# A pairwise-interaction recommender on one core: product tiles of four pairs by half features, half of them added up by DMA

**Trace summary.** One profiled execution on the slowest core, in us unless ns is written; L12 is line 12 of the kernel. 1 busy time (PEld: TensorE's weight loads), 2 busy tenths in 40 slices (PEclk: granted clock), 3 DMA queues, 4 the chain that ended last, 5 costly groups with the idle time before them and its releaser, 6 DMA issues.

```text
span 1331.8 us, 16649 instructions
## 1 busy us (share of the span) xinstructions
PE 1284.0 (96%) x6864; PEld 456.6 (34%) x6864; DVE 902.3 (68%) x783; ACT 166.2 (12%) x217; POOL 604.7 (45%) x646
## 2 busy tenths in 40 slices
PE   0699999999999999999999999999999999999999
PEld 0233333333333333333343333333334333333333
DVE  0377777777527788778715878877761777888870
ACT  0111102001111101000121110100121110100101
POOL 7777777777777771666622660466500000000000
PEclk9899999999999999999999999999999999999999
DMA  5122222222212221222201221222210111111100
GB/s 170 42 60 74 75 74 74 74 60 75 59 43 74 75 74 55 70 71 72 66 14 42 79 63 49 61 70 71 70 32 16 49 48 48 48 48 48 33 0 1
DMA packets 37795, 77.34 MB, mean 58 GB/s; under 512 B 14404, under 2 KB 14404, under 8 KB 37576
## 3 DMA queue, kind: packets, MB, share of 16 engines
q1 hardware_dynamic: 17232, 55.26, 13.0%
q0 software_dynamic: 20480, 21.01, 6.9%
q10 hardware_dynamic: 8, 0.01, 0.0%
HBM read 76.22 MB, written 0.01 MB: 57 GB/s over the span
## 4 chain that ended last, share of the span: by engine, by line
PE 93%; POOL 4%; issue 1%; DMA 0%; ACT 0%
PE t_ps L351 50%; PE z_ps L365 27%; PE t_ps L378 6%; POOL rows L211 4%; PE x_ps L331 3%; PE t_ps L390 2%; PE t_ps L345 1%; PE t_ps L346 1%; PE t_ps L381 1%; PE t_ps L352 1%; PE t_ps L398 1%; DMA rows<-tbl,ids_sb 0%; DMA ids_sb<-ids 0%; ACT z_last L249 0%; ACT y_sb L265 0%
## 5 line engine op out<-in xcount | busy, mean ns | idle before, releaser
L314 DVE TENSOR_TENSOR product<-t_ps,q 128x1024 f32<-128x1024 f32 x760 | 878.9, 1216 | 297.8 <-PE t_ps L352 297.8
L211 POOL DMA_INDIRECT rows<-tbl,ids_sb x640 | 604.1, 944 | 355.9 <-issue 185.6
L352 PE MATMUL t_ps<-q,w 64*128 64x512 f32 x1520 | 713.6, 608 | 0.0
L351 PE MATMUL t_ps<-q,w 64*128 64x512 f32 x1520 | 713.0, 607 | 0.0
L351 PEld LDWEIGHTS t_ps<-q,w 64*128 64x128 f32 x1520 | 262.7, 187 | 395.1 <-DVE product L314 199.9
L365 PE MATMUL z_ps<-product,ones 128*32 128x512 f32 x3120 | 378.3, 599 | 0.0
L352 PEld LDWEIGHTS t_ps<-q,w 64*128 64x128 f32 x1520 | 262.7, 187 | 0.0
L365 PEld LDWEIGHTS z_ps<-product,ones 128*32 128x32 f32 x3120 | 82.0, 109 | 267.7 <-DVE product L314 143.4
L231 ACT COPY q<-x_ps 128x512 f32<-128x512 f32 x80 | 46.8, 585 | 662.1 <-PE x_ps L331 662.1
L331 PE MATMUL x_ps<-ident,rows 128*128 128x128 f32 x320 | 54.6, 295 | 44.8 <-DMA rows<-tbl,ids_sb 44.8
L314 DVE TENSOR_TENSOR product<-t_ps,own_q 128x1024 f32<-128x1024 f32 x20 | 24.5, 1224 | 93.7 <-PE t_ps L346 93.3
(11 more groups left out here) (21 smaller groups left out, 89.6 us busy)
## 6 DMA issues: line engine op xcount, KB each, us to landing
w<-w_steps SPq DMA_DIRECT2D x100, 512.0 KB, 3.4
rows<-tbl,ids_sb POOLq DMA_INDIRECT x640, 2.4
w_sb<-w SPq DMA_DIRECT2D x1, 1792.0 KB, 10.7
w_sb<-w SPq DMA_DIRECT2D x1, 512.0 KB, 11.3
ids_sb<-ids SPq DMA_DIRECT2D x1, 240.0 KB, 8.9
z_last<-dense_t SPq DMA_DIRECT2D x1, 128.0 KB, 8.7
ids_sb<-ids SPq DMA_DIRECT2D x1, 80.0 KB, 2.1
y<-y_sb ACTq DMA_DIRECT2D x4, 2.0 KB
```

The lines of the kernel that those rows point to most:

```text
L211: nc.gpsimd.indirect_dma_start(rows[:, s, t, h * E:(h + 1) * E], None, tables[2 * k + h], bass.IndirectOffsetOnAxis(idx, axis=0)).then_inc ...
L314: nc.vector.tensor_tensor(product[:, i % R_SLOTS, :, :], t_ps[:, SLOT_OF[c, n] % T_SLOTS, :, :], by, ALU.mult)\
L351: nc.tensor.matmul(out[:, 0, :], ws[0:64, 0:P], x[0:64], start=True, stop=True)
L352: last = nc.tensor.matmul(out[:, 1, :], ws[64:128, 0:P], x[64:128], start=True, stop=True)
```

**Starting point.**

| | before |
|---|---|
| time, median of 3 runs | 1333.7 us |
| the profiled execution, its own time | 1333.64 us |
| its span in the profile | 1331.8 us |
| TensorE matmul busy | 1284.0 us (96%) |
| VectorE busy | 902.3 us (68%) |
| ScalarE busy | 166.2 us (12%) |
| GpSimd busy | 604.7 us (45%) |
| TensorE waiting for looked-up rows | 44.8 us, 6 times |
| chain that ended last, by engine | PE 93%, POOL 4% |
| mean granted TensorE clock | 0.997 of full speed |

**Reference program.**

```python
def _L0_rec_ref(inputs, param):            # inputs (B, 40, 64), param (64, 780, 64)
    p = inputs[:, rowidx]                  # field i of each pair
    q = inputs[:, colidx]                  # field j of each pair
    out = jnp.einsum('bie,fie,bif->bi', p, param, q)
    return out[:, None, :]

e = jnp.stack([tbl_0[ids[:, 0]], ..., tbl_39[ids[:, 39]]], axis=1)
z = _L0_rec_ref(e, L0_rec_param).reshape(2048, -1)
h = jnp.concatenate([z, dense_ctx], axis=1)
h = jnp.maximum(h @ W_top1 + b_top1, 0.0)      # 796 -> 512
h = jnp.maximum(h @ W_top2 + b_top2, 0.0)      # 512 -> 256
y = h @ W_top3                                 # 256 -> 1
```

**Change tried.** A tile of products now holds four pairs in strips of 32 features, for each of two first fields: a "half" step computes half of the features of eight pairs, and the other half is the next step, so a unit of two steps stands for eight pairs. Pairs within a group of four fields keep the old forms (a "pair" step, an "own" step). There are still 195 steps a chunk, in 105 units. ScalarE lays out the half features of the second fields (`q_half`, 8 copies for each group of four fields). The first half's products go to `product`, the second half's to `product_y`. For half units with an even number (in the first chunk only from the sixth group of fields on), an adding DMA that GpSimd issues puts `product_y` onto `product`, and TensorE sums one tile; for the others TensorE sums both. Sums are done for four units at a time, six steps later. GpSimd issues the later lookups and the adding DMAs in one order, with one or two lookups a unit. The lists of slots shrink or grow as shown.

```diff
-STEPS = []
-for _k in range(KP):
-    STEPS += [(_k, m) for m in range(_k)]
-    if _k % 4 == 3:
-        STEPS.append((_k, None))
-NS = len(STEPS)
-FIRST = [STEPS.index((k, 0)) if k else 0 for k in range(KP)]
-OWN = [STEPS.index((4 * d + 3, None)) for d in range(KP // 4)]
-GROUP, LAG = 4, 2
-ZT = 64
-NZ = -(-2 * NS // ZT)
...
+STEPS, UNITS, FIRST = [], [], []
+for _d in range(QUADS):
+    FIRST.append(len(STEPS))
+    for _m in range(2 * _d):
+        UNITS.append((len(STEPS), len(STEPS) + 1))
+        STEPS += [("half", _d, _m, 0), ("half", _d, _m, 1)]
+    UNITS.append((len(STEPS),))
+    STEPS.append(("pair", _d, 2 * _d))
+    if _d % 2 == 1:
+        UNITS.append((len(STEPS),))
+        STEPS.append(("own", _d))
+NS, NU = len(STEPS), len(UNITS)
+UNIT_OF = [u for u, steps in enumerate(UNITS) for _ in steps]
...
+GROUP, LAG = 4, 6
+GROUPS = [range(u, u + GROUP) for u in range(0, NU - 1, GROUP)]
+GROUPS[-1] = range(GROUPS[-1].start, NU)
+NG = len(GROUPS)
+GROUP_OF = [g for g, units in enumerate(GROUPS) for _ in units]
+BLOCK = 4
+NZ = -(-NG // BLOCK)
...
-G_SLOTS, W_SLOTS, T_SLOTS, R_SLOTS = 10, 4, 3, 8
-TWICE = 12
+G_SLOTS, W_SLOTS, T_SLOTS, R_SLOTS, Y_SLOTS, QH_SLOTS = 10, 3, 3, 10, 5, 3
+TWICE = 8
...
+def pairs_of(u, h):
+    step = STEPS[UNITS[u][0]]
+    if step[0] == "half":
+        return [(2 * step[2] + h, 4 * step[1] + a) for a in range(4)]
+    if step[0] == "pair":
+        return [(2 * step[2] + h, 4 * step[1] + 2 + a) for a in range(2)]
+    a = 2 * step[1] - 2 + 2 * h
+    return [(2 * a + 2, 2 * a + 3), (2 * a, 2 * a + 1)]
...
+Z_PLACE, Z_ROWS = {}, {}
+for _u in range(NU):
+    for _h in range(2):
+        _blk = GROUP_OF[_u] // BLOCK
+        _nth = 2 * (_u - GROUPS[_blk * BLOCK].start) + _h
+        _at = (_blk, _nth % (3 if _blk == NZ - 1 else 4))
+        Z_PLACE[_u, _h] = _at + (Z_ROWS.get(_at, 0),)
+        Z_ROWS[_at] = Z_ROWS.get(_at, 0) + len(pairs_of(_u, _h))
+def by_dma(c, u):
+    return len(UNITS[u]) == 2 and u % 2 == 0 and (c > 0 or STEPS[UNITS[u][0]][1] >= 5)
...
+Y_SLOT, Y_BEFORE, Y_READS = {}, {}, {}
+def _second_halves():
+    users, reads = [], [0] * Y_SLOTS
+    for c in range(CHUNKS):
+        for u in range(NU):
+            if len(UNITS[u]) == 2:
+                s = len(users) % Y_SLOTS
+                Y_SLOT[c, u] = s
+                Y_BEFORE[c, u] = users[-Y_SLOTS] if len(users) >= Y_SLOTS else None
+                users.append((c, u))
+                if by_dma(c, u):
+                    reads[s] += 1
+                Y_READS[c, u] = reads[s]
...
+    for c in range(CHUNKS):
+        for u in range(NU):
+            for _ in range(2 if c > 0 or u > 24 else 1):
+                if waiting and turned[waiting[0][0] * KP + waiting[0][1] - G_SLOTS] < c * NU + u:
+                    LOOKUPS.setdefault((c, u), []).append(waiting.pop(0))
...
+            def add_halves(c, u):
+                s = Y_SLOT[c, u]
+                pool.wait_ge(product_ready, c * NS + UNITS[u][1] + 1)
+                pool.dma_start(product[:, (c * NU + u) % R_SLOTS, :, :], product_y[:, s, :, :], accum_op=ALU.add)\
+                    .then_inc(halves_added[s], 16)
...
             for c in range(CHUNKS):
-                if c == 1:
-                    pool.wait_ge(more_ids_in, 16)
-                for k in range(KP):
-                    lookup(c, k)
+                for u in range(NU):
+                    if by_dma(c, u):
+                        add_halves(c, u)
+                    for row in LOOKUPS.get((c, u), []):
+                        lookup(*row)
...
+            def lay_halves(c, d):
+                i = c * (QUADS - 1) + d - 1
+                act.wait_ge(q_ready, c * KP + 2 * d + 2)
+                if i >= QH_SLOTS:
+                    pc, pd = divmod(i - QH_SLOTS, QUADS - 1)
+                    act.wait_ge(product_ready, pc * NS + FIRST[pd + 1] + 4 * (pd + 1))
+                for a in range(4):
+                    field = q[64 * (a % 2):64 * (a % 2) + 64, q_place(c, 2 * d + a // 2), :]
+                    for s in range(2):
+                        last = nc.scalar.copy(q_half[EH * a:EH * a + EH, i % QH_SLOTS, s, :],
+                                              field[EH * s:EH * s + EH, :])
+                last.then_inc(halves_ready, 1)
...
+                act.wait_ge(product_ready, (c + 1) * NS + OWN[0] + 1 if c + 1 < CHUNKS else CHUNKS * NS)
...
+            def product_slot(c, n):
+                u = UNIT_OF[n]
+                i = c * NU + u
+                if n == UNITS[u][0]:
+                    if i >= R_SLOTS:
+                        pc, pu = divmod(i - R_SLOTS, NU)
+                        dve.wait_ge(summed, pc * NG + GROUP_OF[pu] + 1)
+                    return product[:, i % R_SLOTS, :, :]
+                s = Y_SLOT[c, u]
+                if Y_BEFORE[c, u]:
+                    pc, pu = Y_BEFORE[c, u]
+                    if by_dma(pc, pu):
+                        dve.wait_ge(halves_added[s], 16 * Y_READS[pc, pu])
+                    else:
+                        dve.wait_ge(summed, pc * NG + GROUP_OF[pu] + 1)
+                return product_y[:, s, :, :]
...
                 for n in range(NS):
-                    i = c * NS + n
-                    k, m = STEPS[n]
-                    if i >= R_SLOTS:
-                        dve.wait_ge(summed, i - R_SLOTS + 1)
-                    dve.wait_ge(t_ready, i + 1)
-                    at = q_place(c, k)
-                    by = own_q[:, :, :] if m is None else q[:, at:at + 1, :].to_broadcast([P, 2, B])
-                    nc.vector.tensor_tensor(product[:, i % R_SLOTS, :, :],
-                                            t_ps[:, SLOT_OF[c, n] % T_SLOTS, :, :], by, ALU.mult)\
+                    step = STEPS[n]
+                    out = product_slot(c, n)
+                    dve.wait_ge(t_ready, c * NS + n + 1)
+                    if step[0] == "half":
+                        i = c * (QUADS - 1) + step[1] - 1
+                        if n == FIRST[step[1]]:
+                            dve.wait_ge(halves_ready, i + 1)
+                        by = q_half[:, i % QH_SLOTS, step[3]:step[3] + 1, :].to_broadcast([P, 2, B])
+                    elif step[0] == "pair":
+                        at = q_place(c, 2 * step[1] + 1)
+                        by = q[:, at:at + 1, :].to_broadcast([P, 2, B])
+                    else:
+                        by = own_q[:, :, :]
+                    nc.vector.tensor_tensor(out, t_ps[:, SLOT_OF[c, n] % T_SLOTS, :, :], by, ALU.mult)\
                       .then_inc(product_ready, 1)
...
-            def sum_features(c, first):
-                for n in range(first, min(first + GROUP, NS)):
-                    i = c * NS + n
-                    pe.wait_ge(product_ready, i + 1)
-                    for h in range(2):
-                        blk, grp, s = z_place(2 * n + h)
-                        if 2 * n + h == blk * ZT and c + blk > 0:
-                            pe.wait_ge(z_ready, c * NZ + blk)
-                        width = 3 if blk == NZ - 1 else 4
-                        in_group = min(ZT, 2 * NS - blk * ZT) // width
-                        last = nc.tensor.matmul(z_ps[32 * grp:32 * grp + 32, :], ones[:, 30 - 2 * s:62 - 2 * s],
-                                                product[:, i % R_SLOTS, h, :],
-                                                start=(s == 0), stop=(s == in_group - 1))
-                    last.then_inc(summed, 1)
+            def sum_features(c, g):
+                blk, nth = divmod(g, BLOCK)
+                if nth == 0 and c + blk > 0:
+                    pe.wait_ge(z_ready, c * NZ + blk)
+                summands = []
+                for u in GROUPS[g]:
+                    summands += [(u, h, product[:, (c * NU + u) % R_SLOTS, h, :]) for h in range(2)]
+                for u in GROUPS[g]:
+                    if by_dma(c, u):
+                        pe.wait_ge(halves_added[Y_SLOT[c, u]], 16 * Y_READS[c, u])
+                    else:
+                        pe.wait_ge(product_ready, c * NS + UNITS[u][-1] + 1)
+                        if len(UNITS[u]) == 2:
+                            summands += [(u, h, product_y[:, Y_SLOT[c, u], h, :]) for h in range(2)]
+                ends = {Z_PLACE[u, h][1]: i for i, (u, h, _) in enumerate(summands)}
+                begun = set()
+                for i, (u, h, tile) in enumerate(summands):
+                    _, grp, r = Z_PLACE[u, h]
+                    weights = ones4[:, 28 - r:60 - r] if len(pairs_of(u, h)) == 4 else ones2[:, 30 - r:62 - r]
+                    last = nc.tensor.matmul(z_ps[32 * grp:32 * grp + 32, :], weights, tile,
+                                            start=(nth == 0 and grp not in begun),
+                                            stop=((nth == BLOCK - 1 or g == NG - 1) and ends[grp] == i))
+                    begun.add(grp)
+                last.then_inc(summed, 1)
...
                 for n in range(NS):
-                    if c > 0 and n == 2:
```

(171 more changed lines are left out.)

59 lines of the change are left out of this document (29 added, 30 removed).

**Outcome.** Change in run time: +7.2%.

The changed kernel takes 1429.1 us (median of 3 runs, 1428.98 to 1429.92) against 1333.7 us: a ratio of 1.0717, 95% interval 1.0693 to 1.0741. The profiled execution has a span of 1427.1 us.

A forecast was written before the change was run, and what follows sets the result against it. The prediction took TensorE to bound the kernel. To the time before, 1333.7 us, it added 35 us for longer bursts and about 15 us for the start, summing to 1384 us; it predicted 1385 us, range 1308 to 1465.

The forecast's parts named there:

- fewer summing matmuls would save nothing: TensorE's sums: matmuls fall from 390 to about 300 a chunk, but rounds stay at some 97 against 97.5.
- VectorE would hold TensorE in the longer bursts: Eight steps without a sum between: VectorE's pace holds TensorE from the sixth, giving 11.5 us, 35 us in all.
- turn: TensorE's change between multiply and sum: about 0.35 us per group less, so 10.7 us for eight steps against 10.98.
- the start would cost about 15 us: At the start, waiting for four fields to be looked up and laid out costs about 15 us.
- The sum of 1384 us: Whole kernel: 35 us for the longer bursts and about 15 us for the start, giving 1384 us.
- The fear that adding doubles the DMA's time: Adding DMA: if adding doubles a plain DMA's 3.4 us for 512 KB, sums wait and 1450 us or more is possible.
- the adds could be the whole loss: Adding DMAs and GpSimd: if adds land late or GpSimd falls behind, sums wait; 1450 us or more is possible.
- The way to the other side, about 1310 us: VectorE catches up inside longer sums, adds land in time, only saved turns count: near 1310 us; faster by over 0.2%: 0.25.

**Why the prediction was right, and where its sum fell short.**

The main cause: the sums did not get shorter although they have fewer matmuls, so nothing paid for what the change adds, and GpSimd, whose lookups and adds go out in one order, has a limit about as high as TensorE's; each hides what lifting the other would give. The runs show it: with the tiles shared out evenly over the four strips the kernel took 1403.5 us, with half of GpSimd's later lookups left out 1407.8 us, with both 1349.7 us, against 1429.1 us with the change and 1333.7 us before. The two together save 79.4 us, as much as 83% of the loss of 95.4 us.

Not all of the 79.4 us is loss that the change brought. Count in rounds, the time of one summing matmul in the busiest of the four strips (0.86 us): a chunk had 98 before, has 100 after the change (101 in the first chunk), and 82 with the tiles shared out. So nine rounds more over the four chunks, about 8 us, are loss; the rest of what the sharing saves is the gain that the change was made for and did not get. What else made the kernel slower is, as an estimate, 15 us at the start, 21 us for GpSimd (the run with fewer lookups), 45 us for VectorE's pace (0.70 us for each group of eight steps, with the prediction's 16 groups a chunk) and 6 us at the end; these parts overlap and were not all run by themselves.

**That fewer summing matmuls would save nothing: right.** The prediction counted about 97 rounds a chunk against 97.5, because the tiles summed in two pieces all lie in strips 2 and 3. Counted from the code it is 100 against 98. The records (two to a matmul) show it: eight records of second halves take 1.89 us, as long as sixteen of first halves, and 1.04 us once they are spread over four strips. Summing matmuls fell from 3120 records to 2440, their busy time rose from 378 to 392 us.

**That VectorE would hold TensorE in the longer bursts: right, a little too small.** In the change eight steps run between two sums (a burst), before it four. The prediction said 11.5 us for eight steps against 10.98; it was 11.68 in undisturbed stretches. One term of it does not fit its own rows: 5.49 us less 1.86 for the sum and four steps of 0.86 leaves a turn of 0.19 us, not 0.35; with that, 10.98 - 0.19 + 0.85 comes to 11.64. The last steps of a burst begin about 1.13 us apart, near the 1.15 us that VectorE needs for a step, instead of 0.86. Without adds, one burst of eight steps took 11.84 us and two of four 11.20, with the same rounds: the length of the burst alone costs 0.64 us. The prediction did not see that VectorE's last product of a burst also waits until the group before is summed, for want of a buffer: 170 us of waits on VectorE. With six buffers of second halves instead of five (and nine of first halves instead of ten) the kernel took 1415.0 us, 14 us less.

**That the start would cost about 15 us: right.** The prediction meant the wait until four fields are looked up and laid out. By the 30th step the kernel is 14.8 us late, and all six changed forms of it, which keep that layout, lose 12 to 14 us there.

**The sum of 1384 us: too low by 45 us, and this is the step that fell short.** The sum has 35 us for the bursts and 15 us for the start. The prediction had GpSimd's 12.5 us for eight lookups and two adds in its hands, and the adding DMA's time, but put both beyond the sum, as what might happen. The time lies in the range because the range left room for that, not because the sum was right. GpSimd took 12.3 us for those, more than TensorE's 11.68. In the first two chunks it waits only 44 us for VectorE and sets the pace most of the time: it is 30% of the chain that ended last, and half of the later lookups left out save 21.3 us. The fear that adding doubles the DMA's time was too dark: it lands in 4.8 us at the median, where a plain DMA of the same size, a load of weights on another queue, took 3.4. The Trainium skill, in DMA: Bandwidth & Descriptors, section Anatomy of one DMA — SWDGE (gpsimd) path, puts a plain DMA that GpSimd issues at 2.0 us and a term for its bytes, an estimate of 3.2 us for 512 KB; no run here has a plain one of that size on GpSimd's queue. The 4.8 us of the adding one lie above it.

**That the adds could be the whole loss: not so.** With no add at all and everything summed in two pieces the kernel took 1418.9 us. The adds leave the sums only a few rounds shorter, 100 instead of 104 a chunk, and are issued by a GpSimd that is nearly full while lookups last.

**The way to the other side, about 1310 us: not seen.** There VectorE was to catch up during the longer sums, and only the turns between multiplies and sums were to count, of which there are half as many. Even with the strips shared out and the lookups thinned the kernel is 16 us slower than before. Followed step by step, it loses 14 us up to the 30th step, gains 9 from there to the end of the third chunk, loses 3 in the last chunk and about 8 after that chunk's last products. Why the end costs that is only read from the trace: the last sum waits 3.5 us for the last adding DMA.

What stays open: how the rest divides between VectorE's pace in the bursts and the loop in which VectorE's product waits for a sum, and the next sum for the adding DMA of that product. No run had short bursts with the same rounds in the whole kernel.

**What to carry to other kernels.**

Count the matmuls of the busiest strip of the array, not all of them: what is taken from strips that then stand idle saves nothing. When two limits lie within a few per cent of each other (here TensorE's 11.68 us and GpSimd's 12.3 us for the same eight steps), price both in the sum, and test fixes together: here the shared strips saved 25.6 us alone, the fewer lookups 21.3 us, and both together 79.4 us. Work moved to an engine that "rests" has to be fitted into the order of what it already issues, stretch by stretch, not into its share of the whole span (45%).

**What the runs showed of the hardware.**

Matmuls into the same strip of 32 rows follow each other while other strips stand idle: eight records into two strips took 1.89 us, eight over four strips 1.04 us, sixteen over four strips 1.92 us.

An adding DMA of 512 KB from one buffer on the chip to another lands 4.8 us after its issue at the median (4.5 to 7.5), and holds GpSimd for 0.84 to 1.04 us. An indirect DMA of 128 rows went out every 1.25 us.

In the run with the strips shared out TensorE waited more ahead of its sums (53 us instead of 32), and its mean granted clock was 0.983 in the profiled execution instead of 0.992 (0.982 to 0.989 over four executions, 0.988 to 0.992 over three). In the stretch from 60 to 120 us of the changed kernel, in which the 9.4 us wait for rows ends, it was 0.86. From 65 to 70 us, right after that wait, it was 0.50, the lower of the clock's two levels (1.2 GHz), and the passes of a multiply began 0.85 us apart; from 71 to 75 us it was 1.00, and they began 0.43 us apart. So the wait cost more than its length.
